# A fused attention and FFN kernel: the FFN of five batches moves inside the attention steps

### What is the reference?

```python
# attention; dk = 16, NH = 8
q = xt @ Wq.T
qh = q.reshape(B, T, NH, dk).transpose(0, 2, 1, 3)
scores = scale * jnp.einsum('bhqd,bhkd->bhqk', qh, qh)
logits = (scores * cmask + (1.0 - cmask) * NEG) * rmask
attn = jax.nn.softmax(logits, axis=-1)
ctx = jnp.einsum('bhqk,bhkd->bhqd', attn, qh)
out = ctx @ Wo.T
...
# FFN; bit_linear rounds x to 8 bits by its row's maximum and w to -1, 0, 1 by its mean
gate = bit_linear(x, w_gate)          # 256 -> 1024
up = bit_linear(x, w_up)              # 256 -> 1024
activated = up * jnp.square(jax.nn.relu(gate))
activated = subln(activated, subln_weight)
return bit_linear(activated, w_down)  # 1024 -> 256
```

### What does the change do?

Step s, for s from 4 to 8, also carries gate, up, relu, the product and the sum of squares of batch s-4, and the rounding, turning and down product of batch s-5, so that five batches run gate and up inside the steps. In them gate and up of a batch share PSUM bank 3, as the turned x does, and scores and logits take turns in banks 0 to 2 from unit FREED on. Step 8 and what follows it, with the rest of batch 4 and batches 5 to 7, are written out by hand on PE, ACT and DVE. The rounding of y goes from ACT to POOL for batches 0 to 4. The turned x has two buffers, and so has the down output in PSUM (in the tail). The up and down weights are loaded one step earlier, the sums of their absolute values are taken in two pieces in steps 2 and 4 instead of 3 and 5, the gain is loaded in step 3, and each output is stored in the step after it is made. On POOL the rounding of the down weight and the splitting of the last two batches stand among the FFN operations of batches 0 and 1.

```diff
+LAG = 4
...
+    INSIDE = B + 1 - LAG
+    FREED = 2 * HEADS * (LAG - 1) + HEADS
...
+        x_int_t = [sb(f"x_int_t{p}", [P, KC, P], BF16) for p in range(2)]
...
-        SC = [psum[:, 0, :], psum[:, 1, :]]
-        LG = [psum[:, 2, :], psum[:, 3, :]]
...
+        def turned_x(b, dt):
+            return psum[:, 3 if b <= INSIDE else 7, 0:KC * P // 2].bitcast(dt).rearrange("p (k m) -> p k m", k=KC)
+        GU_TAIL = {(0, 0): 1, (0, 1): 3, (1, 0): 0, (1, 1): 2}
+        def gu_bank(b, c, w):
+            return psum[:, 3 if b < INSIDE or (b == INSIDE and c == 0) else GU_TAIL[c, w], :]
...
-        DN = psum[:, 5, 0:T]
+        def down_out(b):
+            return psum[:, 6 if b >= INSIDE and b % 2 else 5, T:2 * T]
+        def scores_unit(b, h):
+            return 2 * (HEADS * b + h) - 1
+        def logits_unit(b, h):
+            return 2 * (HEADS * (b + 1) + h)
+        def unit_bank(n):
+            return n % 3 if n >= FREED else n % 4
+        def earlier_in_bank(n):
+            m = n - 1
+            while m >= -1:
+                exists = (m + 1) // 2 < HEADS * B if m % 2 else m >= 2 * HEADS
+                if exists and unit_bank(m) == unit_bank(n):
+                    return m
+                m -= 1
+            return None
...
-            late_weights = {1: (1, wu_t, 0), 2: (1, wu_t, 1), 3: (2, wd_t, 0), 4: (2, wd_t, 1)}
+            late_weights = {0: (1, wu_t, 0), 1: (1, wu_t, 1), 2: (2, wd_t, 0), 3: (2, wd_t, 1)}
...
+            def bank_free(n):
+                m = earlier_in_bank(n)
+                if m is None:
+                    return
+                if m % 2:
+                    pe.wait_ge(max_done, (m + 1) // 2 + 1)
+                else:
+                    pe.wait_ge(probs_done, m // 2 - HEADS + 1)
...
-                    pe.wait_ge(max_done, HEADS * b + h - 1)
+                bank_free(scores_unit(b, h))
+                bank = psum[:, unit_bank(scores_unit(b, h)), :]
                 two = stack[b % 2][:, h // HH, :, :, :]
                 for q in range(TT):
...
+            def gate_or_up(b, c, w):
+                if c == 0 and w == 0:
+                    pe.wait_ge(x_int_t_done, b + 1)
+                if b == 0 and c == 0:
+                    pe.wait_ge(w_ready, PIECES * (w + 1))
+                if b < INSIDE or (b == INSIDE and c == 0):
+                    if w == 1:
+                        pe.wait_ge(relu_done, 2 * b + c + 1)
+                    elif c == 1:
+                        pe.wait_ge(act_done, 2 * b + 1)
+                elif b == INSIDE:
+                    pe.wait_ge(probs_done, HEADS * B - 2 + w)
+                elif b == INSIDE + 1 and (c, w) == (0, 0):
+                    pe.wait_ge(probs_done, HEADS * B)
+                else:
+                    pe.wait_ge(act_done if w else relu_done, 2 * (b - 1) + c + 1)
+                for k in range(KC):
+                    at = k * I + c * HALF
+                    mm = pe.matmul(gu_bank(b, c, w), x_int_t[b % 2][:, k, :], w_int[:, w, at:at + HALF], start=(k == 0), stop=(k == KC - 1))
+                mm.then_inc(gu_done, 1)
...
@@ -416,25 +535,40 @@
                         scores(b, h + 1)
                     if h == HEADS - 1 and s + 1 < B:
                         scores(s + 1, 0)
-                    if old is not None:
-                        if h in (1, 2):
-                            times_v(old, 1, h - 1)
-                        if h == 3:
-                            turn_pv(old)
+                    if old is not None and h in (1, 2):
+                        times_v(old, 1, h - 1)
+                    if f is not None and h in (0, 1):
+                        gate_or_up(f, 0, h)
+                    if h == 2 and s in (2, 4):
+                        sum_up(s // 2)
                     if h == 2 and far is not None:
                         project(far)
+                    if h == 3:
+                        if old is not None:
+                            turn_pv(old)
+                        if y is not None:
+                            turn_y(y)
+                        if f is not None:
+                            gate_or_up(f, 1, 0)
                     if h == 4 and far is not None:
                         turn_q(far)
-                    if h in (5, 6) and prev is not None:
-                        times_v(prev, 0, h - 5)
+                    if h == 5:
+                        if y is not None:
+                            down(y)
+                        if f is not None:
+                            gate_or_up(f, 1, 1)
+                    first = 5 if y is None else 6
+                    if h in (first, first + 1) and prev is not None:
+                        times_v(prev, 0, h - first)
                     if h == 6 and old is not None:
                         turn_ctx(old)
-                        if s in (3, 5):
-                            sum_up(s // 2)
-                    if h == 7 and old is not None:
-                        if s in (3, 5):
-                            pe.wait_ge(w_mean_done, s // 2 + 1)
-                        out_proj(old)
+                    if h == 7:
+                        if old is not None:
+                            if y is not None:
+                                pe.wait_ge(final_done, y + 1)
+                            out_proj(old)
+                        if s + 1 >= LAG:
+                            turn_x(s + 1 - LAG)
 
             pe.wait_ge(ident_done, 1)
             pe.wait_ge(ident_b_done, 1)
...
+            for h in range(HEADS):
+                if h == 0:
+                    turn_max(B - 1, 1)
+                logits(B - 1, h)
...
+            times_v(B - 1, 1, 0)
+            times_v(B - 1, 1, 1)
+            turn_x(INSIDE + 1)
+            gate_up(INSIDE, 1)
+            turn_pv(B - 1)
+            turn_y(INSIDE - 1)
+            gate_up(INSIDE + 1, 0)
+            turn_ctx(B - 1)
+            down(INSIDE - 1)
+            out_proj(B - 1)
+            gate_up(INSIDE + 1, 1)
+            turn_x(B - 1)
+            turn_y(INSIDE)
+            gate_up(B - 1, 0)
+            down(INSIDE)
+            gate_up(B - 1, 1)
+            turn_y(INSIDE + 1)
+            down(INSIDE + 1)
+            turn_y(B - 1)
+            down(B - 1)
...
+                    if f is not None and h in (0, 4):
+                        relu_squared(f, h // 4)
                     if h == 5 and b is not None:
                         place_max(b, 0)
                     if h == 6 and old is not None:
                         copy_ctx(old)
                 if old is not None:
                     copy_attn(old)
+                if f is not None:
+                    sum_squares(f)
+                if s + 1 >= LAG:
+                    copy_x(s + 1 - LAG)
...
+            relu_squared(INSIDE, 0)
+            copy_pv(B - 1)
+            copy_x(INSIDE + 1)
+            relu_squared(INSIDE, 1)
+            relu_squared(INSIDE + 1, 0)
+            copy_ctx(B - 1)
+            sum_squares(INSIDE)
+            copy_attn(B - 1)
+            relu_squared(INSIDE + 1, 1)
+            round_y(INSIDE)
+            copy_x(B - 1)
+            sum_squares(INSIDE + 1)
+            relu_squared(B - 1, 0)
+            round_y(INSIDE + 1)
+            relu_squared(B - 1, 1)
+            sum_squares(B - 1)
+            round_y(B - 1)
...
+            def step(s):
+                b = s if s < B else None
+                old = s - 2 if s >= 2 else None
+                f = s - LAG if s >= LAG else None
+                y = s - LAG - 1 if s > LAG else None
+                for h in range(HEADS):
+                    if b is not None:
+                        row_max(b, h)
+                    if h == 0 and y is not None:
+                        gained_max(y)
+                    if h == 1 and y is not None:
+                        great_scale(y)
+                        invert_great(y)
+                        y_scale(y)
+                        result_scale(y)
+                    if h == 2 and s in (2, 4):
+                        mean_abs(s // 2)
+                    if h == 2 and f is not None:
+                        activate(f, 0)
+                    if h == 3 and b is not None:
+                        first_max(b, 0)
+                        second_max(b, 0)
+                    if h == 4 and old is not None:
+                        normalise(old)
+                    if h == 4 and y is not None:
+                        copy_y(y)
+                    if h == 5 and s + 1 >= LAG:
+                        prepare_x(s + 1 - LAG)
+                    if h == 6 and y is not None:
+                        finish(y)
+                    if h == 6 and f is not None:
+                        activate(f, 1)
+                if b is not None:
+                    first_max(b, 1)
+                    second_max(b, 1)
...
+            def round_y(b):
+                pool.wait_ge(kq_done, b + 1)
+                if b > 0:
+                    pool.wait_ge(yt_done, b)
```

(227 more changed lines are left out.)

95 lines of the change are left out of this document (45 added, 50 removed).

### What did one profiled run look like?

One profiled execution on the slowest core, in us unless ns is written; L12 is line 12 of the kernel. 1 busy time (PEld: TensorE's weight loads), 2 busy tenths in 40 slices (PEclk: granted clock), 3 DMA queues, 4 the chain that ended last, 5 costly groups with the idle time before them and its releaser, 6 DMA issues.

```text
span 158.2 us, 2840 instructions
## 1 busy us (share of the span) xinstructions
PE 115.1 (73%) x854; PEld 61.7 (39%) x854; DVE 99.0 (63%) x224; ACT 98.6 (62%) x189; POOL 88.4 (56%) x178
## 2 busy tenths in 40 slices
PE   0450393999955989979899999975964765975383
PEld 0220151654532656436544544431352343352251
DVE  0050287688734758847696881339786988967731
ACT  3120020677839868698676778879759888887420
POOL 7697039992700669926695000128985887877500
PEclk9999999999999999999999999999599999599755
DMA  4957988067294473773352201200000000000110
GB/s 106 298 213 182 300 236 237 12 205 240 56 271 138 116 236 115 233 211 108 113 156 81 77 1 53 87 0 0 2 4 33 2 31 33 33 2 33 35 37 33
DMA packets 16223, 17.24 MB, mean 109 GB/s; under 512 B 1344, under 2 KB 12112, under 8 KB 16208
## 3 DMA queue, kind: packets, MB, share of 16 engines
q1 hardware_dynamic: 16208, 17.06, 35.6%
HBM read 12.26 MB, written 4.73 MB: 107 GB/s over the span
## 4 chain that ended last, share of the span: by engine, by line
PE 36%; ACT 17%; issue 16%; POOL 11%; DMA 9%; DVE 6%; SPq 3%; DVEq 0%; ACTq 0%; POOLq 0%
PE psum L361 8%; PE psum L349 6%; ACT y_round L627 5%; PE psum L336 4%; PE psum L502 4%; PE psum L490 4%; ACT act_sq L620 3%; ACT relu L610 3%; DMA w_raw<-wu_t 3%; DMA image<-zt 3%; DVE act L741 2%; DMA wq<-wq_t 2%; PE psum L374 2%; PE psum L397 2%; DVE y_int_t L767 2%
## 5 line engine op out<-in xcount | busy, mean ns | idle before, releaser
L654 DVE TENSOR_REDUCE neg_max<-psum 128x2 f32<-128x512 f32 x64 | 42.6, 687 | 22.9 <-PE psum L336 22.5
L531 ACT ACTIVATE probs<-psum 128x512 f32<-128x512 f32 x64 | 37.5, 592 | 13.6 <-PE psum L349 12.7
L336 PE MATMUL psum<-stack 96*128 96x256 bf16 x128 | 27.0, 301 | 9.5 <-DMA stack<-image 9.1
L349 PE MATMUL psum<-stack 99*128 99x256 bf16 x128 | 25.6, 286 | 3.7 <-ACT probs L531 2.8
L883 POOL TENSOR_TENSOR acts_g<-act,gain 128x512 f32<-128x512 f32 x16 | 20.3, 1275 | 6.9 <-DVE act L741 6.0
L361 PE MATMUL psum<-probs,v_sb 128*32 128x256 f32 x256 | 20.2, 391 | 0.0
L816 POOL TENSOR_TENSOR z_sb<-qt,mask_all 128x256 f32<-128x256 f32 x8 | 5.8, 727 | 24.6 <-ACT qt L538 23.4
L887 POOL TENSOR_TENSOR tok<-tok 128x1 f32<-128x1 f32 x40 | 8.0, 200 | 19.0 <-DMA gain<-subln 15.5
L480 PE MATMUL psum<-w_int,x_int_t 128*128 128x512 bf16 x64 | 17.9, 430 | 0.9 <-ACT x_int_t L606 0.9
L336 PEld LDWEIGHTS psum<-stack 96*128 96x128 bf16 x128 | 12.8, 105 | 14.3 <-DMA stack<-image 10.1
L349 PEld LDWEIGHTS psum<-stack 99*128 99x128 bf16 x128 | 10.2, 102 | 15.3 <-ACT probs L531 9.1
(11 more groups left out here) (71 smaller groups left out, 187.6 us busy)
## 6 DMA issues: line engine op xcount, KB each, us to landing
stack<-image SPq DMA_DIRECT2D x32, 192.0 KB, 2.9
image<-zt SPq DMA_DIRECT2D x16, 128.0 KB, 2.6
image<-zt SPq DMA_DIRECT2D x8, 192.0 KB, 2.6
w_raw<-wg_t SPq DMA_DIRECT2D x2, 512.0 KB, 5.2
w_raw<-wu_t SPq DMA_DIRECT2D x2, 512.0 KB, 4.7
w_raw<-wd_t SPq DMA_DIRECT2D x2, 512.0 KB, 4.8
out<-out_sb SPq DMA_DIRECT2D x8, 128.0 KB, 1.7
x_all<-x SPq DMA_DIRECT2D x1, 768.0 KB, 7.3
```

The costliest lines, as they stand in the source:

```text
L336: mm = pe.matmul(SC[h % 2][:, q * T:(q + 1) * T], two[0:KZ, STAT, h % HH, q * P:(q + 1) * P], two[0:KZ, MOV, h % HH, :], start=True, stop= ...
L349: mm = pe.matmul(LG[h % 2][:, k * T:(k + 1) * T], two[0:KL, STAT, h % HH, k * P:(k + 1) * P], two[0:KL, MOV, h % HH, :], start=True, stop= ...
L531: act_e.activation(probs[:, h, :, :].rearrange("p k q -> p (k q)"), LG[h % 2], ACT.Exp, scale=SCALE).then_inc(probs_done, 1)
L654: dve.tensor_reduce(neg_max[:, h, :], SC[h % 2].rearrange("p (q k) -> p q k", q=TT), AX_X, ALU.max, negate=True).then_inc(max_done, 1)
```

### How fast was the old version?

| what | value |
|---|---|
| time, median of 2 runs | 159.2 us (158.78 to 159.61) |
| the profiled execution: its time, its span | 159.95 us, 158.2 us |
| PE busy | 115.1 us (73%) |
| DVE busy | 99.0 us (63%) |
| ACT busy | 98.6 us (62%) |
| POOL busy | 88.4 us (56%) |
| chain that ended last, by engine | PE 36%, ACT 17%, issue 16%, POOL 11%, DMA 9%, DVE 6% |

### What happened to the run time?

Slower: a run takes 3.6% more time than it did.

| | before | after |
|---|---|---|
| time, median | 159.29 us (10 runs, 157.79 to 161.92) | 165.51 us (11 runs, 163.73 to 167.15) |
| ratio, with 95% interval | 1 | 1.0363 (1.0311 to 1.0416) |
| the profiled execution: its time, its span | 159.95 us, 158.2 us | 166.29 us, 164.4 us |
| PE, DVE, ACT, POOL busy | 115.1, 99.0, 98.6, 88.4 us | 117.9, 104.2, 92.5, 94.1 us |

The kernel became 3.6% slower. Some executions of a kernel are 1 or 2% longer than its others, at a lower granted clock; the ratios leave those out, and the profiled execution of after (166.29 us against a median of 165.51) is one of them, so a difference under 1 us between two traces is read only where further traces repeat it.

The account below looks back on a forecast made before the run. The old FFN stage was taken as bound by a chain through ACT and DVE. Attention's end at 102.6 us plus 24.2 us for longer steps gives 126.8; 25 us more gives a span of about 152 and 153 us, range 147 to 159.

Parts of the forecast that it names:

- what follows the attention: Rest of the kernel after attention ends near 126.8 us, batches 5 to 7: 25 us, against 27.9 us before.
- What a step costs with an FFN batch in it: Full steps among 4 to 8: PE work 12.2 us, DVE 11.6, plus 1.2 us of waits, 13.4 us instead of 8.66.
- The rival: Full steps: FFN pieces on ACT and DVE delay in turn, 17.3 us each, kernel about 168 us; slower by over 2%: 0.10.
- The wait for the down weight's rounding: POOL, between batch 0's gains: twelve pieces of about 0.62 us make DVE wait some 2 us.
- the longer steps: Steps 4 to 8 together, with the wait on POOL: attention ends 24.2 us later than 102.6 us.
- the last step: The ninth step, step 8: grows by 3.4 us, where each full step grows by 4.7 us.

### Why was the prediction wrong?

The forecast was 153 us, faster by 4%; the time was 165.5 us, slower by 3.6%. The main cause of the loss is one wait. POOL rounds the down weight (twelve pieces, 8.3 us) between the two halves of batch 0's gain, and DVE, with the maxima of the scores behind it in its list, stands idle for 6.58 us; ACT's exponentials stop for 6.48 us. Step 5 takes 20.82 us where step 6 takes 13.23. With those pieces left out the kernel took 157.48 us. With all the work kept, but half of the pieces moved ahead of the first gain and half behind the second, it took 158.12 us, no longer slower than before.

Two terms of the sum failed. The wait was put at 2 us and cost 7 to 8; what follows the attention was put at 25 us and took 32.

- **What a step costs with an FFN batch in it: right.** Predicted was a full step of 13.4 us, with 12.2 us of PE work and 11.6 us of DVE work, gaining 4.7 us. Steps 6 and 7 took 13.23 and 13.01 us, with PE busy 12.13 and 11.69 and DVE 11.72 and 12.00; they gained 4.57 and 4.35 us. The rival, in which ACT and DVE delay the alternation of scores and exponentials in turn and a step takes 17.3 us, did not occur. That the measured time lies near its 168 us is chance: one stalled step and a longer end made it, not five long steps.
- **The wait for the down weight's rounding: right in kind, sized wrongly, 2 us against 6.58 us on DVE (7.6 us of step 5 above step 6).** The prediction took the pieces' durations but not where they start. DVE made the first product of batch 0 only at 64.39 us, 5.0 us into the step, since in its list the mean of the down weight stands before it, and that waited 3.40 us for ACT's sums; then POOL had 3.1 us of splitting to do before the rounding. So the 8.3 us began 10.2 us into a step of 14.94 us. The last 3.6 us of them ran into step 5, and the second gain, 1.26 us, could only follow them, while DVE needs it ahead of the second maximum of step 5. Adding up POOL's list from the moment of its releaser would have shown it. That a list is taken strictly in its order is what the Trainium skill says of ACT, DVE and POOL ("PSUM — Partial Sum Buffer", Engine vs sequencer instructions: their queues are "strict FIFO"). The trace agrees: POOL held a product back for 7.3 us that was ready at 71.65 us, and DVE held ready scores behind a maximum that was not.
- **What follows the attention: 25 us predicted, 32.1 us measured (last exponential done at 132.30, end at 164.4).** This term missed by as much as the wait did. It was taken from the 27.9 us of the kernel before, from the first relu of batch 5 to the end, less 2.9 us for the part of batch 5 already done. But the last batch ends the kernel, and in the kernel before its attention had long been out of the way: the output of batch 7 was copied at 118.5 us, and its x stood turned at 139.58 us, 9.3 us after that relu and 18.6 us before the end. In the changed kernel batch 7 ends its attention only at 139.72 us, 7.4 us after the last exponential; its x is copied at 143.87 us, 11.6 us after the last exponential and 20.5 us before the end. So each part was longer than in the old tail, by 2.3 and 1.9 us, and the 2.9 us for batch 5 bought nothing: 2.3 + 1.9 + 2.9 = 7.1 us. About 3 us of this were mere order: ACT stood idle 1.92 us and 2.84 us ahead of rounding y of batches 5 and 6, while x and the second relu of batch 7 stood behind in its list. With these moved ahead, and batch 7's gate and up on PE with them, the kernel took 162.66 us. The other 4 us were not taken apart by a run; the serial passage of batch 7 and PE's half clock in its last part (0.53 on average from 153.2 us on) are candidates, not shown.
- **The balance.** Forecast were 24.2 us for the longer steps, against some 30 us less behind the attention. Measured, the last exponential ended 30.4 us later (101.87 and 132.30 us), and what follows it shrank by 24.2 us, from 56.3 to 32.1. Beside the stall, the last step fell short too: from its start to the last exponential it grew by 5.2 us (5.70 to 10.93), where 3.4 were forecast. Without the stall of some 7 us the steps cost about as much as the end saves, and one stall is enough to turn the sign. With both repairs together the kernel took 155.39 us, 2.7% (1.7 to 3.7) under the kernel before. The idea is worth that much, and the forecast's 153 us stood nearer to it than to the kernel that was built.

### What carries over to other kernels?

When work moves from a stage of its own into another pipeline, price it by where each piece starts in its engine's list, not by its length: write down, for the engine with slack, the time of every item after its releaser, and look whether another engine wants something that stands behind. Here a one-off job, the rounding of a weight, cost 8 us between two items that the next engine needed, and almost nothing in the engine's idle time and behind the second of them. In the last stage, look which batch ends the kernel, and whether on any engine it stands behind another batch that is not ready: that order cost 3 us here. A tail whose last input is done early tells too little about one in which that input comes late.

### What did the runs show of the hardware?

A stall can cost PE more than its length. In the changed kernel PE stood idle from 76.1 to 82.16 us. In this time its granted clock fell from full to half speed, from 2.4 to 1.2 GHz, and it was full again only at about 85.5 us, after PE had been at work for 3.3 us.

```profile
78.00:78.50 0.50, 0.00 (x0) 0.00 (x0) 0.00 (x0) 0.00 (x0) 0.34 (x3) 1.00 0.00 0
79.00:85.50 6.50, 3.34 (x16) 1.58 (x17) 5.08 (x11) 1.30 (x3) 4.92 (x8) 0.50 0.00 0
86.00:95.00 9.00, 8.08 (x73) 4.94 (x72) 8.79 (x18) 6.43 (x15) 5.04 (x11) 1.00 0.40 120
```

Over the step the clock averaged 0.84, and the step was 7.1 us longer than with the rounding left out (20.82 against 13.70 us, where the clock was 1.00). With the order of the tail changed alone, the wait on DVE was the same 6.58 us, but the clock averaged 0.77, and the step was 8.4 us longer (22.08). So the same wait cost 7.1 us in one trace and 8.4 us in the other. A low clock is no sign of this stall by itself: with both repairs in, step 5 had 1.00, but step 4 of that trace had 0.88.

POOL is not equally slow at everything. It rounds y (one tensor and a scalar per partition, 128x1024) in 1.12 us, as fast as ACT (1.15 us), while the product of two tensors of half that size (128x512) takes it 1.27 us; a product of that size takes DVE 0.68 us. The Trainium skill says that one-input operations on GpSimd go at roughly line rate and two-input ones at about half of VectorE's speed ("GPSIMD Engine Reference", Engine selection); the durations here point the same way.
